# Eight sublayers without barriers: norms by pairs of tiles, and filler matmuls while TensorE waits

## The chip, the cores and the metric

The kernel runs on all 8 cores of one Trainium2 chip. The metric is the device time of one execution in microseconds, that of the slowest core. Each core computes on its own: there is no exchange between cores.

## The reference, cut to what matters

The model is a stack of four blocks on 4 sequences of 512 tokens of width 128 in float32. Each block has an attention and a feed-forward sublayer, and around each sublayer stands a "sandwich" of layer norms (no gain, no bias):

```
def _layernorm(x, axis=-1, eps=1e-05):
    m = jnp.mean(x, axis=axis, keepdims=True)
    v = jnp.var(x, axis=axis, keepdims=True)
    return (x - m) / jnp.sqrt(v + eps)

for sublayer in (differential attention, gated ffn, band attention, shared-expert ffn,
                 linear attention, expert ffn, causal attention, local transformer of 6 layers):
    x = x + _layernorm(sublayer(_layernorm(x)))
```

The loop is a summary; the sublayers are `diff_attention`, `gated_ffn`, `band_attention`, `shared_expert_ffn`, `linear_attention`, `expert_ffn`, `causal_attention` and `local_transformer` in the kernel.

## The kernel before, in words

Two cores share a sequence. Each holds all 512 tokens as `TILES` = 4 tiles of 128 tokens (tokens on partitions) for the first seven sublayers; for the last, each takes `WORK` = 3 of the 4 tiles. Everything between the sublayers stays in SBUF.

The program is written by hand, engine by engine, with semaphores. A sublayer is one stage, a `nc.Block()` in which each engine has its own program. The norm between two sublayers is a Block of its own. At the end of a Block all engines meet in a barrier and branch to the next; after each sublayer its semaphores are cleared on GpSimd and a second barrier follows (`nc.clear_and_free_semaphores(used)`, `nc.all_engine_barrier()`).

The `norm` between two sublayers works on one DVE chain. `row_statistics` takes mean and variance of all four tiles of the result (bn_stats, then bn_aggr); ScalarE makes 1/sqrt(var + eps) as Ln and Exp (`inverse_deviation`); `add_normed` adds the scaled result to `x`, giving `x1`; `row_statistics` runs on `x1`; ScalarE again; then DVE writes `xn`, TensorE transposes its four tiles, and ScalarE copies them by halves to `xnT`, the next sublayer's input. GpSimd meanwhile updates `x` (four TENSOR_SCALAR). `narrow_and_norm` does the same ahead of the local transformer, picks the 3 tiles and needs no transposes of its own. `final_residual` is the last norm.

Results of four sublayers come out of TensorE into PSUM (`core.y_ps`, all four tiles in bank 6), those of the other three are written by DVE to `core.y`. Linear attention begins with three memsets on GpSimd, for which its first matmuls wait (`S.zeroed`); causal attention begins with one, ahead of the products `ca_qz` on the same engine. All weights are loaded by SyncE: the first ones ahead of the first norm, the rest in `load_later`, which the first sublayer calls.

A float32 matmul of the program is two PE instructions in the trace (x8 where the program has four); a transpose is one.

Of the kernel before, what the change touches and what calls it, by code (L numbers as in the profile page):

```python
# [24 lines left out]
P = 128  # L25
# [8 lines left out]
WORK = 3  # L34
LN_EXP = "natural_log_exp_and_others"
# [26 lines left out]

def views(buf, parts):
# [18 lines left out]

def row_statistics(core, dve, src, tiles, done):

    for t in range(tiles):
        dve.bn_stats(core.bn[:, t], src[:, t])
    dve.drain()
    for t in range(tiles):
        last = dve.bn_aggr(core.mv[:, t], core.bn[:, t])  # L89
    last.then_inc(done, 1)  # L90


def inverse_deviation(core, act, tiles):

    act.activation(core.logs[:, 0:tiles], core.mv[:, 0:tiles, 1], ACT.Ln, bias=core.ln_eps[:])
    act.drain()  # L96
    return act.activation(core.rstd[:, 0:tiles], core.logs[:, 0:tiles], ACT.Exp, scale=-0.5)  # L97


def add_normed(core, dve, src, sems, turn):  # L100

    dve.wait_ge(sems.rstd_ready, turn + 1)
    for t in range(TILES):
        dve.scalar_tensor_tensor(out=core.x1[:, t], in0=src[:, t], scalar=core.rstd[:, t:t + 1], in1=core.x[:, t], op0=ALU.mult, op1=ALU.add)
    dve.tensor_tensor(core.shift[:], core.mv[:, :, 0], core.rstd[:], ALU.mult)
# [3 lines left out]
def norm(core, src):  # L109
# [7 lines left out]
    sems.turns += 1 if src is None else 2  # L117
    sems.calls += 1
    with nc.Block() as block:
        @block.vector  # L120
        def _(dve):
            x1, turn = core.x, t0
            if src is None:
                dve.wait_ge(core.x_loaded, 16)
            else:
                row_statistics(core, dve, src, TILES, sems.var_ready)
                add_normed(core, dve, src, sems, turn)
                x1, turn = core.x1, turn + 1
            row_statistics(core, dve, x1, TILES, sems.var_ready)
            dve.wait_ge(sems.rstd_ready, turn + 1)  # L130
            for t in range(TILES):
                dve.tensor_scalar(core.xn[:, t], x1[:, t], core.mv[:, t, 0:1], core.rstd[:, t:t + 1], ALU.subtract, ALU.mult).then_inc(sems.xn_ready, 1)  # L132

        @block.gpsimd
        def _(pool):
            if src is not None:

                pool.wait_ge(sems.var_ready, t0 + 2)
                for t in range(TILES):
                    pool.tensor_scalar(core.x[:, t], core.x1[:, t], core.shift[:, t:t + 1], None, ALU.subtract)  # L140

        @block.tensor
        def _(pe):
            if src is None:
                pe.wait_ge(core.tables_loaded[0], 16)
            for t in range(TILES):
                pe.wait_ge(sems.xn_ready, c0 * TILES + t + 1)
                pe.transpose(core.ps[:, t // 2, (t % 2) * P:(t % 2 + 1) * P], core.xn[:, t], core.ident[:]).then_inc(sems.turned, 1)  # L148

        @block.scalar  # L150
        def _(act):
            act.preload_act_table_set(LN_EXP)
            for turn in range(t0, sems.turns):
                act.wait_ge(sems.var_ready, turn + 1)
                inverse_deviation(core, act, TILES).then_inc(sems.rstd_ready, 1)
            for half in range(2):
                act.wait_ge(sems.turned, c0 * TILES + 2 * half + 2)
                act.copy(core.xnT[:, half * 2 * P:(half + 1) * 2 * P], core.ps[:, half, 0:2 * P])


def narrow_and_norm(core, src):
# [3 lines left out]
    t0 = sems.turns  # L165
    sems.turns += 2
# [2030 lines left out]
```

## Time and profile before

| | |
|---|---|
| Median of 3 runs | 828.0 us (827.07 to 828.9) |
| Profiled execution, its own time | 824.25 us |
| Spans of the eight cores in it | 812.6 to 821.8 us (core 3 the longest) |
| Granted TensorE clock, mean of each core | 0.901 to 0.912 |
| PE busy, page of the profile | 657.2 us (80%) |
| DVE, ACT, POOL busy | 495.6, 375.6, 220.4 us |
| HBM read | 26.38 MB |

Times are from the span's start. All rows below are of core 3. PE is TensorE's matmuls, PEld its weight loads, PEq its sequencer. A granted clock of 1.00 is 2.4 GHz, 0.50 is 1.2 GHz. In a timeline, "[0.64 <-ACT rstd L97]" says how long the engine sat idle ahead of the row and what ended that. A window whose clock is 0.50 lay wholly at the lower level.

### The profile page before, as it was taken

To read this page: it belongs to the slowest core of one execution; us is meant where nothing else is said; L and a number is where in the kernel's file an instruction comes from. 1 tells how busy PE (TensorE), PEld (TensorE's weight loads), DVE (VectorE), ACT (ScalarE), POOL (GpSimd) and SP (SyncE) were. 2 spreads that over 40 slices of the span, in tenths; PEclk is the share of its full clock that TensorE was granted. 3 is DMA by queue.
4 is the path that set the end of the run, shared out by engine and by line. 5 is a ranking of instruction groups with operands and counts; after the bars stand their busy time and mean duration, and the time that the engine had idled before them with its cause. 6 is when DMAs were issued, how large, how long until landed. Compare 5 with 4: busy or idle time off the path is not lost. (4 is left out here: it accounts for less than half of the span.)

```text
span 821.2 us, 20549 instructions; the slowest of 8 cores (812.6 to 821.8 us)
## 1 busy us (share of the span) xinstructions
PE 657.2 (80%) x8490; PEld 450.9 (55%) x8490; DVE 495.6 (60%) x1096; ACT 375.6 (46%) x686; POOL 220.4 (27%) x189
## 2 busy tenths in 40 slices
PE   4965542999859959993569798899989899899873
PEld 2333331888845636661236566666656666666673
DVE  4453444555545456765457677777767777777832
ACT  4642322544223236552235355555555555555532
POOL 3001112000010032100345445325445444444400
PEclk8777775999979979997689899999999999999986
DMA  6960000000000000000001302303221230310100
GB/s 187 331 221 1 0 0 1 2 1 1 1 1 0 1 0 1 2 1 1 0 20 28 108 22 85 108 21 80 72 63 28 85 102 20 91 24 15 28 15 10
DMA packets 9307, 36.53 MB, mean 44 GB/s; under 512 B 2048, under 2 KB 2560, under 8 KB 7296
## 3 DMA queue, kind: packets, MB, share of 16 engines
q1 hardware_dynamic: 9216, 35.24, 14.6%
q8 instruction: 67, 1.10, 0.6%
q14 instruction: 24, 0.20, 0.1%
HBM read 26.38 MB, written 0.20 MB: 32 GB/s over the span
## 5 line engine op out<-in xcount | busy, mean ns | idle before, releaser
L1474 POOL TENSOR_TENSOR lt_qb<-lt_qa,lt_qb 128x1024 f32<-128x1024 f32 x36 | 84.9, 2358 | 182.3 <-DVE lt_qb L1839 182.3
L1530 PE MATMUL ps<-w_layer,lt_xT 128*128 128x512 f32 x144 | 79.5, 661 | 5.2 <-ACT lt_xT L1708 4.3
L140 POOL TENSOR_SCALAR x<-x,shift 128x128 f32<-128x128 f32 x24 | 14.1, 603 | 257.1 <-DVE mv L89 257.1
L1479 POOL TENSOR_TENSOR lt_rot<-lt_qb,lt_rr 128x1024 f32<-128x1024 f32 x36 | 68.4, 1901 | 34.3 <-ACT lt_rr L228 30.7
L1819 DVE TENSOR_REDUCE lt_ss<-lt_sq 128x16 f32<-128x1024 f32 x36 | 43.7, 1215 | 37.9 <-ACT lt_sq L1715 37.9
L1715 ACT ACTIVATE lt_sq<-ps 128x1024 f32<-128x1024 f32 x36 | 36.9, 1025 | 61.7 <-PE ps L1530 61.7
L1540 PE MATMUL ps<-tables,lt_rot 128*128 128x128 f32 x288 | 41.1, 288 | 16.8 <-POOL lt_rot L1479 16.8
L1540 PEld LDWEIGHTS ps<-tables,lt_rot 128*128 128x128 f32 x288 | 34.4, 149 | 32.4 <-POOL lt_rot L1479 29.9
L148 PE MATMUL ps<-tables,xn 128*128 128x128 f32 x28 | 9.0, 465 | 53.0 <-DVE xn L132 53.0
L1839 DVE TENSOR_TENSOR lt_qb<-ps,lt_rope 128x512 f32<-128x512 f32 x72 | 46.0, 681 | 0.0
L1174 PE MATMUL ps<-ca_kT,ca_qz 128*128 128x384 f32 (+3 forms) x128 | 44.1, 448 | 0.9 <-POOL ca_qz L1163 0.9
L1836 DVE TENSOR_TENSOR lt_qa<-ps,lt_rope 128x1024 f32<-128x1024 f32 x36 | 43.9, 1220 | 0.0
L1246 ACT ACTIVATE ca_pr<-ps,ca_top 128x512 f32<-128x512 f32 (+3 forms) x64 | 31.2, 527 | 25.4 <-DVE ca_top L1271 24.8
L1552 PE MATMUL ps<-w_layer,lt_xT 128*64 128x512 f32 x144 | 41.3, 656 | 1.8 <-DVE lt_qT L1387 1.8
L1271 DVE TENSOR_REDUCE ca_top<-ps 128x1 f32<-128x512 f32 (+3 forms) x64 | 29.1, 486 | 21.5 <-PE ps L1177 20.7
L1584 PE MATMUL ps<-lt_kT,lt_qT 64*32 64x64 f32 (+1 forms) x2688 | 35.2, 217 | 8.5 <-issue 7.7
L1633 PE MATMUL ps<-w_layer,lt_attT 128*128 128x128 f32 x288 | 36.8, 281 | 5.4 <-ACT lt_attT L1760 5.4
L1633 PEld LDWEIGHTS ps<-w_layer,lt_attT 128*128 128x128 f32 x288 | 33.6, 192 | 9.4 <-ACT lt_attT L1760 9.4
L1584 PEld LDWEIGHTS ps<-lt_kT,lt_qT 64*32 64x32 f32 x2688 | 29.0, 106 | 17.8 <-issue 16.6
L1530 PEld LDWEIGHTS ps<-w_layer,lt_xT 128*128 128x128 f32 x144 | 25.8, 209 | 22.2 <-issue 14.5
L148 PEld LDWEIGHTS ps<-tables,xn 128*128 128x128 f32 x28 | 5.1, 182 | 56.4 <-DVE xn L132 48.2
L1610 PE MATMUL ps<-lt_vals,lt_prT 64*32 64x64 f32 x2304 | 32.0, 225 | 4.0 <-issue 4.0
(279 smaller groups left out, 1544.6 us busy)
## 6 DMA issues: line engine op xcount, KB each, us to landing
w_layer<-in_layers SPq DMA_DIRECT2D x6, 1600.0 KB, 9.0
w_layer<-in_layers SPq DMA_DIRECT2D x6, 1152.0 KB, 6.9
lt_vals<-lt_vals SPq DMA_DIRECT2D x36, 128.0 KB
lt_vals<-lt_vals SPq DMA_DIRECT2D x60, 64.0 KB
w_sublayer<-in_weights SPq DMA_DIRECT2D x1, 3076.0 KB, 27.4
w_sublayer<-in_weights SPq DMA_DIRECT2D x1, 2560.0 KB, 19.7
tables<-in_tables SPq DMA_DIRECT2D x1, 1681.0 KB, 11.6
w_sublayer<-in_weights SPq DMA_DIRECT2D x1, 576.0 KB, 5.3
```

What stands on the lines that cost most here:

```text
L1174: pe.matmul(ps[:, c, col:col + (t + 1) * P], qz[:, 2 * (pair % 2) + h, t * P:(t + 1) * P], kT[:, 0:(t + 1) * P], start=True, stop=False, s ...
L1474: pool.tensor_tensor(qb[:, c], qa[:, c], qb[:, c], ALU.add)
L1479: pool.tensor_tensor(rot[:, c].rearrange(heads, c=HD), qb[:, c].rearrange(heads, c=HD), rr[:, c].unsqueeze(2).broadcast_to([P, HEADS, HD]) ...
L1530: last = pe.matmul(ps[:, a, :], turned_input(n), weights(n).qkv[:, a * BANK:(a + 1) * BANK], start=True, stop=True)
L1540: last = pe.transpose(ps[:, 2 * c + p // 4, (p % 4) * P:(p % 4 + 1) * P], rot[:, c, p * P:(p + 1) * P], core.ident[:])
L1552: last = pe.matmul(ps[64 * odd:64 * odd + 64, pair, :], turned_input(n)[:, KEYS * pair:KEYS * (pair + 1)], weights(n).qkv[:, 2 * INNER + o ...
L1584: last = pe.matmul(ps[own:own + WIN, 4 + odd, p * KEYS + at:p * KEYS + at + keys.stop - keys.start], qT[h, n % 2, p, own:own + WIN], kT[h, ...
L1633: last = pe.matmul(ps[:, 6, 0:D], attT[:, p], weights(n).wo[:, p, :], start=(p == 0), stop=(p == PAIRS - 1))
L1715: act.activation(sq[:, c], ps[:, 2 * c:2 * c + 2, :].rearrange(flat), ACT.Square).then_inc((S.q_squared, S.k_squared)[c], 1)
L1819: dve.tensor_reduce(ss[:, c], sq[:, c].rearrange(heads, c=HD), AX_X, ALU.add)
L1836: dve.tensor_tensor(qa[:, c].rearrange(heads, c=HD), src, r[:, 2 * c, t].unsqueeze(1).broadcast_to([P, HEADS, HD]), ALU.mult)
L1839: last = dve.tensor_tensor(qb[:, c].rearrange(heads, c=HD)[:, :, a], src[:, :, o], r[:, 2 * c + 1, t, a].unsqueeze(1).broadcast_to([P, HEA ...
```

## The change

What it does:

- No Blocks, no barriers. `Stage` stands for the Block and writes each engine's instructions one behind the other, so that an engine goes on to the next stage by itself. Semaphores are cleared once, on GpSimd at the start of causal attention, and SyncE waits for that (`after_clearing`).
- New semaphores take the barriers' place: `xnT_ready` (`input_here`), `x_ready`, `zn_ready`, `constants_set`, and a `Result` with a `wait` for each tile.
- The norm works by `HALVES`, two pairs of tiles: statistics of pair A, of pair B, add A, statistics of A, add B, statistics of B, `xn` of A and of B. The result of four sublayers in PSUM is split over banks 6 and 7 by pair (`y_halves`) for three of them, with an increment for each tile; linear attention keeps one wait for all.
- The transposes of the norm write banks 4 and 5 and no longer 0 and 1. The router and the products of the first, fourth and sixth sublayer may begin with half of `xnT`.
- `keep_busy` multiplies the identity with the old `xnT` into a bank that nobody reads: in every norm 512 columns at once, 512 + 256 after pair A's statistics, 512 after those of its `x1`; seven in `narrow_and_norm` (one of them 256 columns); five of 512 in the first attention around the transposes of `rot`; four in the shared-expert ffn. Ahead of the first norm 8 products of the identity with itself run as soon as the first tables are there.

```diff
+def keep_busy(core, pe, columns, bank=0):
+
+    pe.matmul(core.ps[:, bank, 0:columns], core.ident[:], core.xnT[:, 0:columns], start=True, stop=True)
...
-    with nc.Block() as block:
+    block = core.stage
...
+            for pair in HALVES:
+                result.wait(dve, pair[-1])
+                row_statistics(core, dve, result.tile, pair, sems.var_ready)
+            if c0 > 1:
+                dve.wait_ge(sems.x_ready, c0 - 1)
+            x1 = core.x1
+        for pair in HALVES:
+            if result is not None:
+                turn += 1
+                dve.wait_ge(sems.rstd_ready, turn)
+                add_normed(core, dve, result.tile, pair)
+            row_statistics(core, dve, lambda t: x1[:, t], pair, sems.var_ready)
...
+            pe.wait_ge(core.tables_loaded[0], 16)
+            for _ in range(8):
+                pe.matmul(core.ps[:, 0, 0:P], core.ident[:], core.ident[:], start=True, stop=True)
+        else:
+            keep_busy(core, pe, BANK, result.spare)
+            pe.wait_ge(sems.var_ready, t0 + 1)
+            keep_busy(core, pe, BANK, result.spare)
+            keep_busy(core, pe, BANK // 2, result.spare)
+            pe.wait_ge(sems.var_ready, t0 + 3)
+            keep_busy(core, pe, BANK, result.spare)
...
             for t in range(TILES):
+                if t:
+                    keep_busy(core, pe, BANK, 4)
                 pe.wait_ge(S.rotated, t + 1)
...
+            for _ in range(2):
+                keep_busy(core, pe, BANK, 4)
             pe.wait_ge(S.qT_ready, 1)
...
+            core.clear_earlier()
+            pool.drain()
             pool.memset(vals[:], 1.0).then_inc(S.ones_set, 1)
...
-            nc.clear_and_free_semaphores(used)
-            used.clear()
-            nc.all_engine_barrier()
```

TensorE, from the last products of the first attention (into `ps`) to the first of the gated ffn. Before:

```order
L370 MATMUL ps<-w_sublayer,da_attT 128x128 [waits da_attT_ready]
L370 MATMUL ps<-w_sublayer,da_attT 128x128 x3
L249 UNCONDITIONAL_BRANCH
L142 UNCONDITIONAL_BRANCH [waits barrier_Pool_Activation_PE_DVE_SP_release]
L148 MATMUL ps<-tables,xn 128x128 [waits norm_xn_ready] x4
L119 UNCONDITIONAL_BRANCH
L496 UNCONDITIONAL_BRANCH [waits barrier_Pool_Activation_PE_DVE_SP_release]
L501 MATMUL ps<-xnT,gf_wf 128x512 [waits da_lam_sums] x6
```

After; L111 is `keep_busy`, L201 the transposes:

```order
L456 MATMUL ps<-w_sublayer,da_attT 128x128 [waits da_attT_ready]
L456 MATMUL ps<-w_sublayer,da_attT 128x128 x3
L111 MATMUL ps<-xnT,tables 128x512
L111 MATMUL ps<-xnT,tables 128x512 [waits norm_var_ready]
L111 MATMUL ps<-xnT,tables 128x256
L111 MATMUL ps<-xnT,tables 128x512 [waits norm_var_ready]
L201 MATMUL ps<-tables,xn 128x128 [waits norm_xn_ready] x4
L591 MATMUL ps<-xnT,gf_wf 128x512 [waits gf_weights_ready,norm_xnT_ready]
```

The two branches with their barriers are gone, and four fillers stand between the last product and the transposes.

VectorE in the norm behind the first attention, from the result in `ps` to `xn`. Before:

```order
L86 BN_STATS bn<-ps 128x6 x4
L89 BN_AGGR mv<-bn 128x2 x4
L104 SCALAR_TENSOR_TENSOR x<-ps,rstd,x 128x128 x4
L105 TENSOR_TENSOR shift<-mv,rstd 128x4
L86 BN_STATS bn<-x 128x6 x4
L89 BN_AGGR mv<-bn 128x2 x4
L132 TENSOR_SCALAR xn<-x,mv,rstd 128x128 x4
```

After, up to the statistics of the second pair of `x1`:

```order
L117 BN_STATS bn<-ps 128x6 x2
L120 BN_AGGR mv<-bn 128x2 x2
L117 BN_STATS bn<-ps 128x6 x2
L120 BN_AGGR mv<-bn 128x2 x2
L136 SCALAR_TENSOR_TENSOR x<-ps,rstd,x 128x128 x2
L137 TENSOR_TENSOR shift<-mv,rstd 128x2
L117 BN_STATS bn<-x 128x6 x2
L120 BN_AGGR mv<-bn 128x2 x2
L136 SCALAR_TENSOR_TENSOR x<-ps,rstd,x 128x128 x2
L137 TENSOR_TENSOR shift<-mv,rstd 128x2
L117 BN_STATS bn<-x 128x6 x2
L120 BN_AGGR mv<-bn 128x2 x2
```

The same operations now stand in pairs, so that one pair is on VectorE while ScalarE has the other's variance. The add of pair A comes behind both statistics.

GpSimd from the norm ahead of linear attention into it. Before:

```order
L140 TENSOR_SCALAR x<-x,shift 128x128 [waits norm_var_ready]
L140 TENSOR_SCALAR x<-x,shift 128x128 x3
L119 UNCONDITIONAL_BRANCH
L733 UNCONDITIONAL_BRANCH [waits barrier_Pool_Activation_PE_DVE_SP_gather]
L735 MEMSET la_qz 64x2x512
L737 MEMSET la_qz 64x2x512
L739 MEMSET la_vals 128x1040
```

After:

```order
L183 TENSOR_SCALAR x<-x,shift 128x128 [waits norm_var_ready]
L183 TENSOR_SCALAR x<-x,shift 128x128 x3
L848 MEMSET la_qz 64x2x512
L850 MEMSET la_qz 64x2x512
L852 MEMSET la_vals 128x1040
```

The three memsets stay behind the update of `x`; the barrier between them is gone.

## Rows read from the trace of the kernel before

**Rows 1.** Timeline, first stage boundary: start us, us, engine line op.
```profile
56.91 2.07 PE L370 MATMUL ps<-w_sublayer,da_attT 128*128 128x128 f32 x8 [0.67 <-ACT da_attT L405]
...
59.88 0.89 DVE L86 BATCH_NORM_STATS2 bn<-ps 128x6 f32<-128x128 f32 x4 [4.82 <-PEq L2070]
...
61.87 1.13 DVE L104 SCALAR_TENSOR_TENSOR x<-ps,rstd,x 128x128 f32<-128x128 f32 x4 [0.64 <-ACT rstd L97]
...
63.15 0.87 DVE L86 BATCH_NORM_STATS2 bn<-x 128x6 f32<-128x128 f32 x4
...
64.57 2.34 POOL L140 TENSOR_SCALAR x<-x,shift 128x128 f32<-128x128 f32 x4 [42.71 <-DVE mv L89]
...
65.11 1.32 DVE L132 TENSOR_SCALAR xn<-x,mv,rstd 128x128 f32<-128x128 f32 x4 [0.64 <-ACT rstd L97]
...
67.00 0.37 ACT L158 COPY xnT<-ps 128x256 f32<-128x256 f32 x1 [0.21 <-PE ps L148]
...
68.08 2.93 PE L501 MATMUL ps<-xnT,gf_wf 128*128 128x512 f32 x3 [1.12 <-DVE gf_wf L491]
```

**Rows 2.** Timeline, first row of the norm behind band attention.
```profile
110.14 0.87 DVE L86 BATCH_NORM_STATS2 bn<-y 128x6 f32<-128x128 f32 x4 [0.78 <-PEq L2070]
```

**Rows 3.** Windows of core 3: stretch, length, busy by engine, PEclk, DMA.
```profile
20.10:29.40 9.30, 9.28 (x48) 3.45 (x48) 1.72 (x5) 4.31 (x6) 1.76 (x2) 0.53 1.01 338
29.40:36.30 6.90, 6.33 (x72) 2.73 (x68) 4.00 (x8) 5.37 (x7) 0.00 (x0) 1.00 0.94 309
53.00:67.60 14.60, 5.34 (x20) 3.66 (x19) 6.07 (x28) 3.62 (x8) 2.34 (x4) 0.50 0.02 9
67.70:73.10 5.40, 5.02 (x6) 2.18 (x7) 1.44 (x4) 1.80 (x2) 0.00 (x0) 0.50 0.00 0
89.00:93.60 4.60, 4.57 (x9) 2.53 (x10) 0.69 (x1) 0.59 (x1) 0.00 (x0) 0.50 0.02 5
117.90:121.00 3.10, 3.08 (x7) 2.49 (x8) 0.09 (x1) 0.00 (x0) 0.00 (x0) 0.50 0.00 0
138.80:144.50 5.70, 5.69 (x15) 3.63 (x16) 1.27 (x2) 2.65 (x5) 0.00 (x0) 0.50 0.01 3
242.00:247.20 5.20, 5.20 (x12) 3.19 (x13) 2.50 (x22) 1.34 (x3) 0.00 (x0) 0.50 0.02 3
391.10:394.00 2.90, 2.84 (x4) 1.29 (x5) 0.00 (x0) 0.01 (x1) 0.75 (x3) 0.50 0.00 0
420.00:815.00 395.00, 347.13 (x6537) 241.85 (x6535) 276.56 (x453) 212.31 (x381) 163.53 (x116) 0.96 0.19 52
```

**Rows 4.** Timeline, start of linear attention.
```profile
135.61 0.94 POOL L735 MEMSET la_qz<- 64x1024 f32 x1 [0.71 <-POOLq L119]
...
138.81 2.04 PE L749 MATMUL ps<-xnT,w_sublayer 128*128 128x512 f32 x2 [3.86 <-POOL la_vals L739]
```

**Rows 5.** Timeline, start of causal attention.
```profile
297.57 1.80 POOL L1157 MEMSET ca_vals<- 128x2048 f32 x1 [0.71 <-POOLq L119]
...
300.38 4.03 POOL L1163 TENSOR_TENSOR ca_qz<-ca_qT,tables 128x512 f32<-128x512 f32 x4 [1.00 <-ACT ca_qT L1251]
```

**Rows 6.** Timeline, start of the local transformer.
```profile
386.90 0.20 ACT L97 ACTIVATE rstd<-logs 128x3 f32<-128x3 f32 x1
...
388.26 1.28 ACT L1791 ACT_TABLE_LOAD   x1 [1.15 <-PEq L174]
...
390.84 0.27 ACT L1708 COPY lt_xT<-ps 128x128 f32<-128x128 f32 x1
```

**Rows 7.** Timeline, the last norm.
```profile
816.09 0.68 DVE L86 BATCH_NORM_STATS2 bn<-z 128x6 f32<-128x128 f32 x3 [1.05 <-PEq L2070]
```

**Rows 8.** DMA issues, the first tables: size, us from issue to landing.
```profile
tables<-in_tables SPq DMA_DIRECT2D x1, 170.0 KB, 2.6
```

**Rows 9.** Timeline, first products of the kernel.
```profile
1.20 0.41 SPq L2054 DMA_DIRECT2D tables<-in_tables  x1
...
7.84 4.81 PE L344 MATMUL ps<-w_sublayer,xnT 128*128 128x384 f32 x8 [0.70 <-PEq L119]
```

More of the change, by code:

```diff
@@ L93, in inverse_deviation, with add_normed, norm @@
 def inverse_deviation(core, act, tiles):
-    act.activation(core.logs[:, 0:tiles], core.mv[:, 0:tiles, 1], ACT.Ln, bias=core.ln_eps[:])
+    a, b = tiles[0], tiles[-1] + 1
+    act.activation(core.logs[:, a:b], core.mv[:, a:b, 1], ACT.Ln, bias=core.ln_eps[:])
     act.drain()
[L97 to L105, printed above, removed]
+    return act.activation(core.rstd[:, a:b], core.logs[:, a:b], ACT.Exp, scale=-0.5)
+def add_normed(core, dve, src, tiles):
+    a, b = tiles[0], tiles[-1] + 1
+    for t in tiles:
+        dve.scalar_tensor_tensor(out=core.x1[:, t], in0=src(t), scalar=core.rstd[:, t:t + 1], in1=core.x[:, t], op0=ALU.mult, op1=ALU.add)
+    dve.tensor_tensor(core.shift[:, a:b], core.mv[:, a:b, 0], core.rstd[:, a:b], ALU.mult)
     dve.drain()
-def norm(core, src):
+def norm(core, result):
     nc = core.nc
@@ L116, in norm @@
     t0, c0 = sems.turns, sems.calls
-    sems.turns += 1 if src is None else 2
+    sems.turns += 2 if result is None else 4
     sems.calls += 1
-    with nc.Block() as block:
[L120 to L130, printed above, removed]
-            for t in range(TILES):
[L132 to L158, printed above, removed]
@@ new lines, in _ @@
+    @block.scalar
+    def _(act):
+        act.preload_act_table_set(LN_EXP)
+        if result is None:
+            act.wait_ge(core.constants_set, 1)
+        for turn in range(t0, sems.turns):
+            act.wait_ge(sems.var_ready, turn + 1)
+            inverse_deviation(core, act, HALVES[turn % 2]).then_inc(sems.rstd_ready, 1)
+        for half in range(2):
+            act.wait_ge(sems.turned, c0 * TILES + 2 * half + 2)
+            act.copy(core.xnT[:, half * 2 * P:(half + 1) * 2 * P], core.ps[:, 4 + half, 0:2 * P]).then_inc(sems.xnT_ready, 1)
@@ L163, in narrow_and_norm, with input_here @@
+def input_here(core, pe, half):
+    pe.wait_ge(core.norm.xnT_ready, 2 * (core.norm.calls - 1) + half + 1)
+def narrow_and_norm(core, result):
     nc = core.nc
     sems = core.norm
[L165 to L166 removed]
+    t0, c0 = sems.turns, sems.calls
+    sems.turns += 3
+    block = core.stage
     def pick(eng, dst, tiles):
@@ new lines, in _ @@
+    def _(dve):
+        for pair in HALVES:
+            result.wait(dve, pair[-1])
+            row_statistics(core, dve, result.tile, pair, sems.var_ready)
+        dve.wait_ge(sems.x_ready, c0 - 1)
+        for i, pair in enumerate(HALVES):
+            dve.wait_ge(sems.rstd_ready, t0 + i + 1)
+            add_normed(core, dve, result.tile, pair)
+        for t in range(TILES):
+            dve.tensor_scalar(core.x[:, t], core.x1[:, t], core.shift[:, t:t + 1], None, ALU.subtract)
+        dve.drain()
+        pick(dve, core.xw[:], core.x)
+        dve.drain()
+        row_statistics(core, dve, lambda t: core.xw[:, t], range(WORK), sems.var_ready)
+        dve.wait_ge(sems.rstd_ready, t0 + 3)
+        for u in range(WORK):
+            last = dve.tensor_scalar(core.z[:, u], core.xw[:, u], core.mv[:, u, 0:1], core.rstd[:, u:u + 1], ALU.subtract, ALU.mult)
+        last.then_inc(sems.zn_ready, 1)
```

236 lines of the change are left out of this document (161 added, 75 removed).

## The prediction

> **What bounds the kernel now.** I read the spans of the cores first, then the timeline at each stage boundary, then the granted clock in windows. No engine bounds the whole: the kernel is a chain of stages, and at each boundary one chain DVE, ACT, PE is all that runs. The reader should see three things.
>
> First, the boundary. The last products of the first attention end at 56.91 + 2.07 = 58.98; DVE begins statistics at 59.88, having waited for the barrier's release; the last copy of `xnT` ends at 67.37, and the next sublayer's first product starts at 68.08 [rows 1]. That is 9.1 us. The other boundaries repeat it: 0.8 to 0.9 ahead of the statistics (0.78 where DVE itself ends the stage [rows 2]), 7.49 for the norm, 0.3 behind it; together 8.6. The extra 0.4 of the first is DVE's weight conversion, which also waits behind the barrier.
>
> Second, what bounds a boundary is not always that chain. Linear attention's first product waits 3.86 us for GpSimd's memsets [rows 4]; causal attention's scores wait for `ca_qz`, which stands behind a memset of 1.80 on the same engine [rows 5]; the local transformer's first copy comes as two table loads of 1.28, queued from 388.26, end [rows 6].
>
> Third, the clock. In the norm after the first attention PE works 5.34 of 14.6 us and the clock is 0.50; the next sublayer's first 5 us are still at 0.50 with PE full. The same stands at the start of most stages, and in the first of the four score rounds of the first attention [rows 3].
>
> **The change, part by part.** Costs of the new norm come from [rows 1]. DVE sits idle for 0.64 ahead of 61.87, so from 61.23: four tiles' statistics take 61.23 - 59.88 = 1.35, a pair about 0.8, since starting and draining is paid again; Ln and Exp 0.64; the add of four tiles with `shift` 63.15 - 61.87 = 1.28, a pair 0.75; `xn` of four 1.32, a pair 0.66; the last transpose and copy end 67.37 - 66.43 = 0.94 behind the last `xn`. ScalarE's 0.64 now lies under the other pair's work everywhere, for both exchanges, so DVE runs through: 0.8 x 4 + 0.75 x 2 + 0.66 x 2 + 0.94, with some 0.1 of semaphore steps, is 7.1 where it was 7.49. That is little: the norm was mostly DVE work, and the pairs cost half of the wait they hide. Where pair A's result comes early (both sublayers that end in split PSUM banks ahead of a norm), its 0.8 lies under the last products: 6.3. The direct wait costs 0.06 in place of 0.8 to 0.9 in front, and 0.06 in place of 0.3 behind.
>
> Boundary by boundary, old minus new:
> 1. To gated ffn: 9.1 - (0.06 + 6.3 + 0.06) = 2.7. The conversion of the gate weights (0.3) ends before `xnT` does.
> 2. To band attention: 8.6 - 6.4 = 2.2.
> 3. To shared expert: 8.55 - 7.2 = 1.4, and 0.5 more because two tiles may start on half of `xnT`: 1.9.
> 4. To linear attention: GpSimd decides. `x` is updated once the fourth statistics are there, 4.8 after the start, for 2.34 [rows 1]; then the memsets until the product, 138.81 - 135.61 = 3.2 [rows 4]: 10.4 against 7.73 + 3.2 = 10.9; with the 0.78 in front, 1.3.
> 5. To expert ffn: 8.65 - 7.2, plus the half: 1.9.
> 6. To causal attention: GpSimd again, 4.8 + 2.34 + 1.80 = 9.0, and the clearing of semaphores, which no row shows alone. Its bounds are nothing and the 0.78 that the whole barrier with its clearing takes; I take 0.3, since the copy of a semaphore range is one instruction. `ca_qz` then starts at 9.3, against 7.49 + 0.25 + 300.38 - 297.57 = 10.55 now [rows 5]; with the front 2.0.
> 7. To the local transformer: the table loads follow ACT's Exp, which ended at 387.10, at once and no longer at 388.26: 1.16. The front gives 0.85, pair A under the products 0.8 and the hidden Exp of the first turn a little: 2.9.
> 8. The end: DVE's 1.05 ahead of the last statistics [rows 7] goes, and the table load moves under the ffn: 1.05.
> 9. The start: the 8 products are 16 instructions. At the low clock eight of this shape took 2.07 [rows 1], so 4.1 us from 1.20 + 2.6 = 3.8 [rows 8, 9] to 8.0, past the 5.6 at which `xn` is ready. The first products then start at 9.2 and not 7.84. If the clock has risen they take half of the 0.6 each of now (4.81 for 8), and the first rotated tile is some 0.4 late; else 1.3. I take -0.4.
>
> Sum without any clock: 15.5.
>
> **The clock.** Fillers cannot be late while the clock is high: 512 columns are two instructions of 0.43. At the low level L501 shows 0.98 for one alone and 0.85 in a row [rows 1], so the three blocks of fillers take 1.7, 2.6 and 1.7: in the 4.6 us between the products' end and the first `xn` they would delay the transposes by 1.4. If fillers hold the clock, the cold stretches fall to half where PE sets the pace: (5.02 + 4.57 + 3.08 + 5.20 + 2.84) / 2 = 10.4, the first score round 9.3 - 6.9 = 2.4, and 28 transposes about 0.9 in all: 13.7 [rows 3]. Linear attention's 5.69 is left out, because PE idles 3.5 us before it even now, with GpSimd's memsets ahead. Causal attention's products lie under GpSimd. How much of the 13.7 comes is the main unknown; bounds are 0 and 13.7 + 2.8. In the new norm PE works 0.85 + 1.28 + 0.85 + 1.2 = 4.2 of 6.4 us, against 5.34 of 14.6 with a low clock now and 6.33 of 6.90 with a high one [rows 3]. It is nearer the second, but its last 3 us hold only transposes. I take two thirds, 9.1; this is a choice, and no row of before decides it.
>
> The Trainium skill, TensorE: Matmul & The Clock Gate, Part 1, says that the moment at which the clock changes is not tied to the kernel and differs between runs. By that, some boundaries on some cores would fall back, and the slowest core gets the least; that is the third rival below.
>
> Sum: 15.5 + 9.1 = 24.6, so 824.25 - 24.6 = 799.6 in a profiled execution. The median before is 828.0, 1.0045 of the profiled one; that makes **803**.
>
> One rule speaks against term 7. Both loads of [rows 6] take 1.28, one behind the other. The Trainium skill, ScalarE: Activation LUTs, What ACT_TABLE_LOAD costs, puts a switch at 2.66 with its drain; two would then end 5.3 after the Exp, term 7 would be near 0.2 and the sum 21.9. The row has a duration for the same thing, so the sum goes by it.
>
> **Rivals.**
> - *The clock is held everywhere.* For it: the fillers stand in every gap, and between the shared expert's steps. Against: GpSimd's memsets. 15.5 + 13.7 = 29.2, or 32.0 with linear attention's 2.8; 824.25 less these is 795 and 792, and by the median 799 and 796. I call it 794 to 799. Chance 0.18.
> - *The main case*, between a third and nearly all of the clock term: 799 to 808. Chance 0.47.
> - *The fillers do not hold the clock.* For it: PE has nothing but transposes in the last 3 us of a norm. 15.5, less up to 1.4 at each of two or three boundaries where fillers are late (3.2): 12.3 to 15.5, by the median 812 and 815; with a third of the clock term 808. Chance 0.22.
> - *The start is late.* SyncE no longer waits for a barrier ahead of the later loads, so they compete with the first weights. Were x, tables and first weights each to land twice as late as the 2.6 of [rows 8], the first product would be 3 to 5 us late: 806 to 813. Against: they are first in the queue. Chance 0.04.
> - *Slower.* The local transformer, unchanged, has a mean clock of 0.96 over 395 us [rows 3]: 0.04 / 0.5 x 395 = 32 us at the low level, costing up to 16. Its start moves by some 23 us, and if the falls of the clock depend on where its steps lie, there may be more. To eat the 24.6 gained and 2 more takes 53 us more at the low level, a mean clock of 0.89. Against: no core is under 0.90 even over the whole program. From 0.89 down it decides, at 830 and more. Chance 0.09, 0.02 of it within 0.2% of before.
>
> **The numbers.** The range takes in the main case, most of the held clock and most of the unheld one: 795 to 816, leaving some 0.2 out. A measurement of this kernel can tell about 0.2% (1.7 us) from no change. Faster: 0.18 + 0.47 + 0.22 + 0.04 = 0.91; same 0.02; slower 0.07.
>
> **What would show it.** Timeline at the first boundary: statistics of pair B within 0.1 of the last product, `xnT` complete 6.4 behind it. Linear attention's first product behind GpSimd's memset, about 10.4 after the norm's start. The table loads right behind the Exp. Windows over each norm: clock 1.00 where the term holds, 0.50 where it does not, and then 0.85 for each product that follows. The first product near 9.2 and not 7.84. The prediction is wrong if DVE waits for ACT in the new norm, if the transposes start more than 5.4 behind the statistics, or if the local transformer's length changes by more than 4.

## The result and the profile after

The changed kernel took 811.42 us (median of 6 runs, 806.9 to 865.16), the kernel before 828.07 (6 runs, 827.07 to 828.9). The ratio of the two is 0.9752, with a 95% interval of 0.972 to 0.9784: 807.5 us on the scale of before. The ratio leaves out executions in which one die was slowed as a whole or more than the other, and the median does not, so the two differ, in some of the variants below by more than here. It is faster by 2.5%; the forecast was 803 with a range of 795 to 816.

The first view to open is the one of the cores. Span of each core of the profiled execution, and its mean granted clock:
```profile
core 0: 801.1 us, clock 0.928
core 1: 803.5 us, clock 0.924
core 2: 793.9 us, clock 0.947
core 3: 778.9 us, clock 0.964
core 4: 802.3 us, clock 0.928
core 5: 805.6 us, clock 0.924
core 6: 787.9 us, clock 0.959
core 7: 781.4 us, clock 0.960
```
Before, the eight cores lay within 812.6 to 821.8 us at 0.901 to 0.912. Now they are far apart. Cores 3 and 7 gained 43 and 31 us, cores 0 and 1 only 19 and 14, 4 and 5 only 18 and 10. The time is that of the slowest core, so most of what cores 3 and 7 gained does not reach it. A pattern in pairs (0 with 1, 4 with 5) is not made by the program, which is the same on all.

The windows tell where the pairs lose. Stretch, length, busy time of PE, PEld, DVE, ACT and POOL, then the granted clock, DMA share and GB/s; first core 5:
```profile
65.00:67.00 2.00, 2.00 (x6) 0.93 (x5) 0.89 (x2) 0.65 (x2) 0.00 (x0) 1.00 0.00 0
70.00:72.00 2.00, 2.00 (x17) 2.00 (x17) 0.58 (x3) 0.00 (x0) 0.00 (x0) 0.81 0.00 0
119.00:219.00 100.00, 95.20 (x530) 79.57 (x529) 44.43 (x105) 37.14 (x66) 5.15 (x7) 0.78 0.00 1
219.00:273.00 54.00, 47.48 (x224) 31.23 (x224) 25.66 (x97) 14.44 (x29) 2.44 (x4) 0.95 0.00 1
227.00:228.00 1.00, 1.00 (x11) 1.00 (x9) 1.00 (x3) 0.00 (x0) 0.00 (x0) 1.00 0.00 0
420.00:770.00 350.00, 321.35 (x6144) 223.70 (x6145) 262.74 (x425) 199.83 (x361) 158.30 (x112) 0.98 0.21 58
```
then core 3:
```profile
170.00:190.00 20.00, 20.00 (x149) 18.02 (x149) 11.35 (x28) 7.78 (x15) 0.00 (x0) 1.00 0.00 1
119.00:219.00 100.00, 94.02 (x626) 78.94 (x626) 52.83 (x137) 40.62 (x74) 0.90 (x3) 0.97 0.00 1
219.00:273.00 54.00, 50.35 (x215) 30.29 (x214) 29.61 (x105) 16.01 (x32) 3.80 (x7) 0.97 0.00 1
420.00:770.00 350.00, 317.45 (x6141) 225.14 (x6139) 255.87 (x422) 198.28 (x357) 148.09 (x103) 0.98 0.20 57
```
and core 0, of the same die as core 3:
```profile
170.00:190.00 20.00, 20.00 (x119) 17.41 (x118) 10.08 (x22) 8.59 (x15) 0.00 (x0) 0.81 0.00 1
```
Core 5 works at 1.00 until 67 us, then at 0.81, until it is back at 1.00 from 227 us; windows below 0.81 in between, as that of 0.78, hold a short fall to 0.50 as well. 0.81 is neither of the clock's two levels (0.50 is 1.2 GHz, 1.00 is 2.4 GHz), and in the profiled execution of before it does not occur. Core 3 has none of it, and the late windows of both read 0.98. Cores 0, 1 and 4 show the same 160 us as core 5; cores 2, 3, 6 and 7 do not. I call this stretch the cap. Inside linear attention it is worth 17 us: from its first product to that of the expert stage core 5 takes 117.2 us (125.70 to 242.88), core 3 100.2 (119.47 to 219.70), before it was 103.2.

The first boundary on core 3 answers to [rows 1]. Timeline: start us, us, engine, line, operation:
```profile
53.67 2.07 PE L456 MATMUL ps<-w_sublayer,da_attT 128*128 128x128 f32 x8 [0.68 <-ACT da_attT L490]
54.93 0.50 DVE L117 BATCH_NORM_STATS2 bn<-ps 128x6 f32<-128x128 f32 x2 [2.64 <-PE ps L456]
...
55.54 3.73 PE L111 MATMUL ps<-xnT,tables 128*128 128x512 f32 x8
...
55.78 0.49 DVE L117 BATCH_NORM_STATS2 bn<-ps 128x6 f32<-128x128 f32 x2
...
59.40 1.32 DVE L175 TENSOR_SCALAR xn<-x,mv,rstd 128x128 f32<-128x128 f32 x4
...
59.77 1.33 PE L201 MATMUL ps<-tables,xn 128*128 128x128 f32 x4 [0.50 <-DVE xn L175]
...
61.14 0.37 ACT L213 COPY xnT<-ps 128x256 f32<-128x256 f32 x1 [0.32 <-PE ps L201]
...
61.56 0.70 PE L591 MATMUL ps<-xnT,gf_wf 128*128 128x512 f32 x1 [0.46 <-ACT xnT L213]
```
Pair A's statistics start at 54.93, under the last products, which end at 55.74; pair B's follow at 55.78. The last `xnT` copy ends at 61.51, 5.8 behind the products, and the next product starts at 61.56. It was 9.1 from the last product to the next stage's first, and is 5.8. Twelve products of the gated ffn take 5.42, or 0.45 each, where the first three of before took 0.98 each. The fillers (L111) are what holds that clock: without them the same place is at 0.50, as the first experiment shows. Fewer words for the other places of the trace: the start of the kernel,
```profile
4.05 3.78 PE L191 MATMUL ps<-tables 128*128 128x128 f32 x16 [4.05 <-DMA tables<-in_tables]
...
8.82 1.55 PE L426 MATMUL ps<-w_sublayer,xnT 128*128 128x384 f32 x4
```
the start of linear attention (against [rows 4]),
```profile
113.84 2.35 POOL L183 TENSOR_SCALAR x<-x,shift 128x128 f32<-128x128 f32 x4 [11.21 <-DVE mv L120]
...
118.25 0.97 POOL L852 MEMSET la_vals<- 128x1040 f32 x1
...
119.47 2.04 PE L862 MATMUL ps<-xnT,w_sublayer 128*128 128x512 f32 x2 [3.97 <-POOL la_vals L852]
```
the local transformer's (against [rows 6]) and the end (against [rows 7]):
```profile
359.01 0.20 ACT L129 ACTIVATE rstd<-logs 128x3 f32<-128x3 f32 x1
359.24 1.28 ACT L1929 ACT_TABLE_LOAD   x1
...
361.82 0.27 ACT L1846 COPY lt_xT<-ps 128x128 f32<-128x128 f32 x1
```
```profile
773.38 0.29 DVE L2061 TENSOR_TENSOR z<-ps,lt_zb 128x128 f32<-128x128 f32 x1 [1.74 <-PE ps L1810]
773.76 0.68 DVE L117 BATCH_NORM_STATS2 bn<-z 128x6 f32<-128x128 f32 x3
```
The warm-up ends at 7.83 and puts off the transposes, so the first product comes at 8.82, 1 us later than before. Linear attention's product waits for GpSimd's third memset, as it did, and comes 10.25 behind the norm's first statistics at 109.22; 10.4 was forecast. The table load follows the Exp at once (359.24), and the last statistics start 0.09 behind the last result instead of 1.05.

### The profile page after: what moved, and what is told of

Same layout as the page of the kernel before. It is cut to its first block, busy times and chain, and to the rows that moved or that the text cites. A ratio compares the mean times of both kernels' runs of the same rounds, so it can differ in the third digit from the quotient of the medians.

```text
span 805.6 us, 20524 instructions; the slowest of 8 cores (778.9 to 805.6 us)
## 1 busy us (share of the span) xinstructions
PE 697.8 (87%) x8586; PEld 474.1 (59%) x8586; DVE 495.3 (61%) x1103; ACT 382.7 (48%) x714; POOL 221.0 (27%) x189
## 4 chain that ended last, share of the span: by engine, by line
PE 39%; issue 24%; ACT 13%; POOL 9%; DVE 8%; POOLq 5%; DVEq 2%; ACTq 0%
POOL lt_rot L1615 6%; PE ps L1304 4%; POOLq L1611 4%; PE ps L1667 3%; ACT L1922 3%; PE ps L893 2%; PE ps L1677 2%; PE ps L915 2%; PE ps L1315 2%; PE ps L872 2%; ACT L1934 2%; PE ps L917 2%; PE ps L1770 1%; ACT lt_pr L1889 1%; PE ps L1721 1%
## 5 line engine op out<-in xcount | busy, mean ns | idle before, releaser
L1667 PE MATMUL ps<-w_layer,lt_xT 128*128 128x512 f32 x144 | 76.5, 640 | 3.0 <-ACT lt_xT L1846 3.0
L1677 PE MATMUL ps<-tables,lt_rot 128*128 128x128 f32 x288 | 40.4, 286 | 15.5 <-POOL lt_rot L1615 15.4
L111 PE MATMUL ps<-xnT,tables 128*128 128x512 f32 (+1 forms) x80 | 40.9, 640 | 6.0 <-DVE mv L120 5.8
L1721 PEld LDWEIGHTS ps<-lt_kT,lt_qT 64*32 64x32 f32 x2688 | 28.8, 106 | 17.8 <-issue 16.7
L306 ACT ACTIVATE lt_sd<-lt_sd 128x1 f32<-128x1 f32 x18 | 3.6, 203 | 67.4 <-DVE lt_sd L2031 67.4
## 6 DMA issues: line engine op xcount, KB each, us to landing
tables<-in_tables SPq DMA_DIRECT2D x1, 1681.0 KB, 13.7
```

Of the source, the lines that this page charges most:

```text
L111: pe.matmul(core.ps[:, bank, 0:columns], core.ident[:], core.xnT[:, 0:columns], start=True, stop=True)
L1667: last = pe.matmul(ps[:, a, :], turned_input(n), weights(n).qkv[:, a * BANK:(a + 1) * BANK], start=True, stop=True)
L1677: last = pe.transpose(ps[:, 2 * c + p // 4, (p % 4) * P:(p % 4 + 1) * P], rot[:, c, p * P:(p + 1) * P], core.ident[:])
L1721: last = pe.matmul(ps[own:own + WIN, 4 + odd, p * KEYS + at:p * KEYS + at + keys.stop - keys.start], qT[h, n % 2, p, own:own + WIN], kT[h, ...
```

## The experiments

Two theories stood. *A*: the fillers hold the clock in the norms and bring on the cap, so on the slowest core they pay for themselves at best; what the kernel gained is structure (barriers, pairs). *B*: the cap comes of the shorter boundaries themselves, which leave the engines less rest, and without fillers the loss would only be larger. Eleven variants and one repetition were run; `...` marks what is left out of a diff. All medians are over 6 runs or more.

**No fillers.** In the kernel after, `keep_busy` does nothing, and the products ahead of the first norm go:

```diff
-    pe.matmul(core.ps[:, bank, 0:columns], core.ident[:], core.xnT[:, 0:columns], start=True, stop=True)
+    pass
...
-            for _ in range(8):
-                pe.matmul(core.ps[:, 0, 0:P], core.ident[:], core.ident[:], start=True, stop=True)
```

> The changed kernel without any filler matmul (none in the norms, the first attention, the shared expert, nor ahead of the first norm); barriers gone and pairs kept. Theory A (the stretch at a granted clock of 0.81 from 67 to 226 us on some cores comes from the fillers): no window at 0.81 on any core, all eight spans within 10 us of each other, and a gain of my structural sum, 15.5 us, so about 812. Rival B (0.81 comes with the missing barriers, because the cores' dense stretches now lie otherwise): 0.81 shows here too, some cores 15 to 25 us longer, 815 to 835.

Measured: 806.23 us, ratio 0.9719 (0.9686 to 0.9751). No core is at 0.81, and the spans are 793.6 to 803.0: that is what A said. The time is 6 below its 812; the account of the structure comes back to this. The kernel without the fillers is no slower than with them by these two ratios (0.9719 against 0.9752, intervals that overlap); the repetition below bears on this too. B falls. The first boundary of core 3 in this variant, the window of its norm first:
```profile
57.50:63.30 5.80, 1.39 (x4) 0.73 (x4) 5.34 (x25) 2.66 (x10) 2.07 (x3) 0.50 0.00 0
...
55.32 2.08 PE L454 MATMUL ps<-w_sublayer,da_attT 128*128 128x128 f32 x8 [0.67 <-ACT da_attT L488]
...
57.43 0.49 DVE L117 BATCH_NORM_STATS2 bn<-ps 128x6 f32<-128x128 f32 x2
...
61.05 1.32 DVE L175 TENSOR_SCALAR xn<-x,mv,rstd 128x128 f32<-128x128 f32 x4
...
62.94 0.37 ACT L211 COPY xnT<-ps 128x256 f32<-128x256 f32 x1 [0.32 <-PE ps L199]
...
63.36 2.93 PE L589 MATMUL ps<-xnT,gf_wf 128*128 128x512 f32 x3 [0.46 <-DVE gf_wf L578]
```
From the products' end at 57.40 to the first product it takes 5.96. The fillers, then, hardly shorten the chain of the norm (5.96 against 5.82); they shorten what runs before and behind it on PE. Over the variant without fillers, core 3 gained 11.8 us up to the local transformer's projections (362.14 against 373.93). It is the best of the four cores without the cap; their mean gains 8.9.

**The kernel after once more**, on the chip of the other runs.

> The changed kernel itself, unchanged, to see on how many cores and in how many executions the stretch at 0.81 comes. Theory A: in every execution at least two cores are 15 us or more above the shortest core, the slowest at 802 to 812. Theory C (0.81 was an accident of one execution): most executions have all cores within 10 us, at 780 to 790.

Measured: 810.41 us, ratio 0.9674 (0.9619 to 0.9729). Only the three fastest of its 8 executions count for the ratio. By the medians the kernel with fillers is 4.2 us slower than without (806.23), by the ratios 3.7 us faster (0.9719 against 0.9674), with intervals that overlap. In the 8 executions the slowest core took 797 to 863, and only the fastest, 796.91, had all eight cores together (780.7 to 795.6) with no pair that stands out. In the others one or more pairs or a die stand out, not the same each time: cores 0 and 1 at 819.8 and 828.6 in one, in which core 5 took 780.8. In the profiled execution cores 0 and 1 have the cap from 68 to 228 us and cores 4 and 5 from 13 to 173. By the clocks of the cores the cap is thus the usual case, and where it falls differs between executions.

**Fillers that multiply zeros:**

```diff
-    pe.matmul(core.ps[:, bank, 0:columns], core.ident[:], core.xnT[:, 0:columns], start=True, stop=True)
+    pe.matmul(core.ps[:, bank, 0:columns], core.ident[:], core.zeros[:, 0:columns], start=True, stop=True)
...
-                pe.matmul(core.ps[:, 0, 0:P], core.ident[:], core.ident[:], start=True, stop=True)
+                pe.matmul(core.ps[:, 0, 0:P], core.ident[:], core.zeros[:, 0:P], start=True, stop=True)
```

> All fillers kept in place and size, but they multiply the identity with a buffer of zeros instead of the old inputs. Theory A1 (0.81 follows what the fillers' data switch): no core at 0.81, the low stretches of 0.50 in the norms still gone, all cores near the 779 to 788 us of the untouched cores: 785 to 790. Theory A2 (0.81 follows TensorE being occupied, whatever the data): as the changed kernel, 805 to 812 with two to four cores near 800. Theory A3 (zeros do not count as work): clock 0.50 in the norms as without fillers, about 812.

Measured: 812.01 us, ratio 0.98 (0.9756 to 0.9844). The cap is there on cores 0, 1, 4 and 5 from 13 to 173 us, and on cores 4 and 5 a second time from 239 to 398 us; these two are the slowest (818.4 and 823.2 us). Windows of core 0:
```profile
20.00:170.00 150.00, 130.35 (x677) 77.89 (x676) 74.42 (x233) 63.62 (x117) 15.39 (x22) 0.78 0.20 68
174.00:234.00 60.00, 54.98 (x388) 47.04 (x386) 32.88 (x93) 21.77 (x43) 1.22 (x3) 1.00 0.00 1
```
That is answer A2: what the fillers multiply makes no difference that shows.

**The fillers alone, in the kernel before** (its barriers, its norm by four tiles):

```diff
+                keep_busy(core, pe, BANK, spare)
+                pe.wait_ge(sems.var_ready, t0 + 1)
+                keep_busy(core, pe, BANK, spare)
+                keep_busy(core, pe, BANK // 2, spare)
...
```

> The kernel before, with its barriers and its norms of four tiles, plus the same fillers at the same points (512 columns at once, 512 and 256 after the first statistics, 512 after those of x1). Theory A: the clock gain without the structural gain. Cores left at 1.00 gain 8 to 14 us (814 to 820); if fillers alone are enough for 0.81, some cores show it and the slowest gains little, 820 to 832. Rival B: no 0.81, about 816.

Measured: 834.98 us against 828.39, ratio 1.0002 (0.9957 to 1.0047). Six cores have the cap, all but 6 and 7; two of the eight rows of cores:
```profile
core 2: 830.8 us, clock 0.908
...
core 7: 813.1 us, clock 0.941
```
In this kernel too the fillers bring it on, with all the idle time that the barriers leave. That speaks against B a second time. Cores 6 and 7, without the cap, start the local transformer at 379 us, where they did at 391 and 388 before, so they gain from the fillers up to there; a longer local transformer (438 and 434 us, 428 and 425 before) takes it back, and why it is longer is open.

**The norms' fillers alone**, none at the start and none in the shared expert:

```diff
-            for _ in range(8):
-                pe.matmul(core.ps[:, 0, 0:P], core.ident[:], core.ident[:], start=True, stop=True)
...
-                    keep_busy(core, pe, BANK, 4)
...
-            keep_busy(core, pe, BANK, 7)
```

> The kernel after with the filling products of the norms alone (ahead of the first stage, inside the first attention and inside the shared expert there are none). The capped stretches (granted clock 0.81 for about 160 us on a pair of cores) began at 13, 67 and 239 us in the runs so far, so two theories stand. Theory 1: any stretch in which the cores of a die fill their waits at the same time can set it off, so the norms' fillers do it alone: 0.81 appears again, mostly from a norm at 67 us or later, and the time is 806 to 813 us. Theory 2: the dense start sets it off (warm-up, first attention): no core shows 0.81, every core gains what the unlimited cores gained from the norms' fillers, about 8 of 12 us below the kernel without fillers, and the time is 793 to 800 us.

Measured: 820.57 us, 797.44 to 823.26; it has no ratio. Both answers occur. The profiled execution has no core at 0.81, spans of 784.6 to 796.1, and 797.44 us in all: this is what the forecast's clock term would have brought. In the others pairs of cores take up to 822.0, with other cores down to 785 to 795. Read as the cap, theory 1 has it right that the norms' fillers suffice; its 806 to 813 was too low, and why this kernel loses more than the one with all fillers stays open.

**Fillers on 32 rows and 32 columns of the array:**

```diff
-    pe.matmul(core.ps[:, bank, 0:columns], core.ident[:], core.xnT[:, 0:columns], start=True, stop=True)
+    pe.matmul(core.ps[0:32, bank, 0:columns], core.ident[0:32, 0:32], core.xnT[0:32, 0:columns], start=True, stop=True)
...
```

> The kernel after with every filling product cut to 32 of the 128 rows and 32 of the 128 columns of the array, for the same number of moving columns, so that TensorE is occupied for as long. Theory 1: the limit follows how long TensorE is occupied: 0.81 appears as often as before, and the time is 807 to 813 us. Theory 2: it follows how much of the array works: no 0.81, and since the engine is as occupied as before the full clock is held in the norms as on the unlimited cores (779 to 788 us by core in the kernel after): 786 to 795 us. Theory 3: a small product counts neither for the limit nor for keeping the clock: clocks as in the kernel without fillers (0.91 to 0.92) and 804 to 809 us.

Measured: 806.67 us, ratio 0.9725 (0.9693 to 0.9756), all cores at 0.914 to 0.926 in the profiled execution and none at 0.81: theory 3. The products ahead of the first norm are cut in the same way, here and in the next variant. The window of the first norm on core 2:
```profile
60.00:67.80 7.80, 7.41 (x14) 1.93 (x12) 5.86 (x27) 2.72 (x10) 2.73 (x4) 0.50 0.00 0
67.90:73.50 5.60, 5.60 (x9) 2.46 (x10) 0.69 (x1) 1.91 (x3) 0.00 (x0) 0.68 0.00 0
```
PE is busy for 7.41 of 7.80 us, a larger share than on core 3 of the kernel after in its norm (4.69 of 5.70 us, at a clock of 0.92), and the clock is at its lower level all the same. The busy share that the profile shows does not tell whether fillers will work.

**Fillers on all rows and 64 columns:**

```diff
-    pe.matmul(core.ps[:, bank, 0:columns], core.ident[:], core.xnT[:, 0:columns], start=True, stop=True)
+    pe.matmul(core.ps[0:64, bank, 0:columns], core.ident[:, 0:64], core.xnT[:, 0:columns], start=True, stop=True)
...
```

> The kernel after with every filling product cut to all 128 rows and 64 of the 128 columns of the array (the 32 by 32 ones brought no 0.81 stretch and no clock: 806.7 us). Theory 1: what counts for the clock and for the limit is the same quantity, so half the array either gives both, with 0.81 stretches and 806 to 813 us, or neither, 804 to 808 us. Theory 2: the limit asks for more of the array than the clock does: full clock in the norms, no core at 0.81, all cores at 780 to 795 us, and 787 to 797 us in all.

Measured: 812.16 us, ratio 0.9808 (0.9737 to 0.9878). Cores 0 to 5 have the cap from 67 us, cores 6 and 7 from 369 us, and before that those two follow core 3 of the kernel after (linear attention's first product at 123 and 121 us, there 119.5). So both came together again: these fillers hold the clock and bring on the cap. Neither of the two sizes tried does one alone.

**Pairs undone**, without fillers and without barriers:

```diff
-HALVES = (range(0, 2), range(2, 4))
+HALVES = (range(0, 4),)
```

> The kernel without fillers and without barriers (806.2 us) whose norms take all four tiles at once again, as the kernel before did. The prediction puts the pairs at 0.4 us of a norm (7.1 against 7.5) and at up to 1.2 us where the first pair's statistics run beside the last products (four boundaries of seven): together 3 to 6 us, so 809 to 812 us. If the chain through ScalarE (two waits in place of one, four activations in place of two) eats that, it is 805 to 808 us, and all of the 22 us is the barriers' and the clearing's.

Measured: 817.24 us, ratio 0.9841 (0.9806 to 0.9877), 11 us more than with the pairs, where 3 to 6 were expected. The first boundary of core 4:
```profile
55.52 2.08 PE L447 MATMUL ps<-w_sublayer,da_attT 128*128 128x128 f32 x8 [0.68 <-ACT da_attT L481]
57.63 0.89 DVE L117 BATCH_NORM_STATS2 bn<-ps 128x6 f32<-128x128 f32 x4 [3.50 <-PE ps L447]
...
62.84 1.32 DVE L175 TENSOR_SCALAR xn<-x,mv,rstd 128x128 f32<-128x128 f32 x4 [0.64 <-ACT rstd L129]
...
64.73 0.37 ACT L207 COPY xnT<-ps 128x256 f32<-128x256 f32 x1 [0.20 <-PE ps L195]
...
65.15 2.07 PE L582 MATMUL ps<-xnT,gf_wf 128*128 128x512 f32 x2 [0.46 <-DVE gf_wf L571]
```
From the products' end at 57.60 to the last copy's end at 65.10 it takes 7.50, against 5.91 with pairs: 1.6 at this boundary. The mean of the eight cores at the start of the local transformer's projections is 382.0 with four tiles and 373.7 with pairs, so 8.3 of the 11 us lie ahead of it. The other 4 are in the local transformer, which this edit does not touch. The rest of the structure's gain, 12 us from 829.24 (the kernel before beside these runs) to 817.24, is that of the barriers and clearings.

**GpSimd's memsets ahead of its update of `x`**, without fillers, in linear and causal attention:

```diff
+            core.stage_over(pool)
...
+            core.update_x(pool)
...
-            (narrow_and_norm if k == 7 else norm)(core, result)
+            if k == 7:
+                narrow_and_norm(core, result)
+            else:
+                norm(core, result, k in (4, 6))
```

> The kernel without fillers (806.2 us) with GpSimd's memsets for the linear and the causal attention put ahead of its update of x. If the memsets decide when these two stages start, as the prediction's steps 4 and 6 have it, the first product of the linear attention comes some 2.5 to 3 us earlier after the norm's start and that of the causal attention some 1.5 to 2 us: 801 to 803 us. If the clock or the norm itself decides, under 1 us in all: 805 to 807 us.

Measured: 803.54 us, ratio 0.9676 (0.964 to 0.9711). On core 0 it takes 16.3 us from the shared expert's first product to linear attention's instead of 19.7: 3.4 gained, so GpSimd did decide there. From the expert stage's to causal attention's it takes 54.7 against 54.9: nothing to speak of, where 1.5 to 2 were expected. The two timelines at causal attention, first with early memsets (core 0), then without (core 0):
```profile
273.37 1.80 POOL L1290 MEMSET ca_vals<- 128x2048 f32 x1 [47.82 <-DVE mv L120]
...
281.44 0.60 ACT L1388 ACTIVATE ca_qT<-ps 128x512 f32<-128x512 f32 x1 [0.93 <-PE ps L1346]
...
282.12 3.04 POOL L1300 TENSOR_TENSOR ca_qz<-ca_qT,tables 128x512 f32<-128x512 f32 x3 [1.16 <-ACT ca_qT L1388]
```
```profile
283.93 1.80 POOL L1285 MEMSET ca_vals<- 128x2048 f32 x1 [0.83 <-issue]
...
285.16 0.60 ACT L1379 ACTIVATE ca_qT<-ps 128x512 f32<-128x512 f32 x1 [0.93 <-PE ps L1337]
...
285.84 3.03 POOL L1291 TENSOR_TENSOR ca_qz<-ca_qT,tables 128x512 f32<-128x512 f32 x3
```
Without fillers the memset ends at 285.73 and ACT's copy of `ca_qT` at 285.76: the two are level, and taking the memset away leaves the copy. `ca_qz` starts 2.8 behind the stage's first product in both.

**Where fillers can stand.** Three variants on the one with early memsets put fillers back in one place each, by a switch in `keep_busy`: at the start and in the first attention; in the norms of the first three boundaries; in those of the last three.

```diff
 def keep_busy(core, pe, columns, bank=0):
+    if not core.fill:
+        return
...
         for k, sublayer in enumerate(SUBLAYERS):
+            core.fill = k in (1, 2, 3)
```

> The kernel with early memsets and no fillers (803.5 us), with the filling products of the start put back: those ahead of the first stage and those inside the first attention. The 0.81 stretches began at 13, 67 and 239 us in the runs so far. If the dense start sets off those at 13 us, pairs of cores show 0.81 from there for some 160 us and the time is 810 to 820 us. If a norm's fillers are needed, no core shows it, the gated feed-forward starts 1.5 to 2 us earlier and the time is 800 to 803 us.

Measured: 811.62 us, ratio 0.9791 (0.9732 to 0.9849). The profiled execution (805.66) has no 0.81, in others pairs stand out (in one, cores 0 and 1 at 824.1 and 814.0, clock 0.880 and 0.898, where the rest has 0.913 to 0.918).

> The kernel with early memsets and no fillers (803.5 us), with the norms' fillers at the first three boundaries alone (ahead of the gated feed-forward, the band attention and the shared expert). Unlimited cores gained some 5 to 6 us there. If these fillers can set off the 0.81 stretch that began at 67 us: 813 to 822 us with it, in most executions. If it takes the dense start besides: no 0.81 and 797 to 800 us.

Measured: 801.41 us, ratio 0.9677 (0.9621 to 0.9733). The profiled execution has no 0.81; in one of six a pair stands out (cores 2 and 3 at 812.0 and 810.6, clock 0.891 and 0.893).

> The kernel with early memsets and no fillers (803.5 us), with the norms' fillers at the last three boundaries alone (ahead of the expert feed-forward, the causal attention and the local transformer). Unlimited cores gained 3.8 us there up to the start of the local transformer. If these can set off the stretch that began at 239 us: 810 to 820 us. If not, this is a gain without the limit: 798 to 801 us, below both kernels and every variant so far.

Measured: 810.05 us, ratio 0.9781 (0.973 to 0.9831). Again none in the profile (803.72), and in one other a pair stands out (cores 0 and 1 at 809.5 and 809.6, clock 0.913, where the other pair of the die has 0.934 and 0.942). The variant is slower than early memsets alone (0.9781 against 0.9676, intervals apart), and one such execution does not account for it; the rest stays open.

No place owns the cap, as far as the cores' mean clocks tell. Take how far the clocks of a die's two pairs lie apart. In 39 executions of the kernel before beside these runs it is 0.018 at most, and 0.012 in the 25 of the four variants without full or half fillers (none, small, four tiles, early memsets). It is more in 5 of 6 executions with the norms' fillers alone, 4 of 6 with those of the start, 1 of 6 with the early norms' and 1 of 6 with the late norms'. That these pairs are capped is not shown by windows: of these four sets only executions without 0.81 were profiled. The early norms' set costs the least, and with it the time is level with early memsets and no fillers (0.9677 and 0.9676). These two are the best versions found, at 803.5 and 801.4 us, below the changed kernel and the one before.

## Why the prediction held, and where it failed

The time is inside the range, and the forecast of 803 is 4.5 us below the ratio's 807.5. That it came so near is luck: two errors cancelled. Structure gave more than was summed, and the clock term, forecast at 9.1, gave nothing that is sure on the slowest core.

**Structure, 15.5.** Without fillers the kernel gains 2.8%, 23 us; between the profiled executions it is 20.0 (824.25 to 804.26). By the first products of core 3 in the variant without fillers, old minus new, step by step:

| step | predicted | measured |
|---|---|---|
| 1, to gated ffn | 2.7 | 4.5 |
| 2, to band attention | 2.2 | 2.4 |
| 3, to shared expert | 1.9 | 2.8 |
| 4, to linear attention | 1.3 | 1.2 |
| 5, to expert ffn | 1.9 | 2.6 |
| 6, to causal attention | 2.0 | 0.7 |
| 7, to the local transformer's projections | 2.9 | 2.8 |
| 8, the end | 1.05 | 1.0 |

A measured step holds the stage ahead of the boundary too. Step 1's boundary itself gave 9.1 - 5.96 = 3.1; the rest lies in the first attention, whose low-clock stretch falls elsewhere. Steps 5 and 6 belong together, since the expert stage may start on half of `xnT` but needs the rest soon: 3.3 against 3.9. The mis-sized term was the norm: with an early pair A it takes 5.9, not 6.3, and 6.7 without it (272.50 to 279.20 at causal attention in the variant with early memsets), not 7.1, as the six steps of pairs ahead of `xn` take 4.45 together (272.50 to 276.95) and not 4.7. The boundary without pairs takes 7.50, so pairs give some 0.4 more at each of the seven boundaries than was summed. (Three sublayers end in split banks, not two as the prediction's text has it; its steps 1, 2 and 7 count all three.)

The steps measured sum to 18.0, the start adds 0.2. The remaining 5 us of core 3 lie in the local transformer, which no edit touches: from its projections to the end core 3 takes 430.6 us before and 424.4 without fillers, 1.0 of it step 8. But cores differ by as much within one kernel (422 to 431 before, 420 to 428 without fillers). The mean of the eight cores is 426.8 before and 424.2 without fillers, so little more than step 8 is left; the boundaries with the start give 17.8 by the mean (391.5 to 373.7).

In the changed kernel itself the same part of core 3 takes 416.8, 13.8 less than before, and the mean of the cores 420.1, 6.7 less. The clock of core 3 reads 0.98 there, and 0.96 before; why it is higher where no filler stands is open. The prediction called itself wrong from a change of 4 there, and by that mark it was. Its other two signs did not come: at the first boundary DVE runs through the new norm, and the transposes start 4.8 behind the statistics (59.77 and 54.93).

Step 4's mechanism, GpSimd deciding, is shown by early memsets (3.4 us). Step 6 named GpSimd too, and there it was no more than level with ACT. Step 7's table loads came as said, two of 1.28 in a row behind the Exp: the first starts at 359.24, and the copy behind both at 361.82.

**The start, -0.4.** The warm-up took 3.78, from 4.05 to 7.83, about as forecast (3.8 to 8.0), and the first product came at 8.82. Against 7.64 without the warm-up that is 1.2 late. The eight first products then take 2.84 instead of 4.81, but this gives nothing back at once, since TensorE waits for GpSimd's rotated tile next: its first transpose there starts at 13.85, against 12.91 before and 12.74 without the warm-up. So the start costs 0.9 and not 0.4.

**The clock, 9.1.** As far as the engine's two levels go, the size was right. At the start of the local transformer's projections the four cores without the cap stand at 364.8 on the mean, where the eight cores without fillers stand at 373.7: 8.9 gained. Core 3 gained most, 11.8 of the 13.7 possible, and its norms read 0.92 and more but for those ahead of linear attention (0.74 from 108 to 122 us) and the expert stage (0.87 from 216 to 222 us).

What failed is the sentence "How much of the 13.7 comes is the main unknown; bounds are 0 and 13.7 + 2.8": the lower bound left out that holding the clock can have a price of its own. The four capped cores start the projections at 383.6 on the mean, 18.8 behind the other four and 9.9 behind the cores without fillers. On the slowest core the term is 804.26 - 806.9 = -2.6 in the profiled executions, 806.23 - 810.41 = -4.2 by the medians of the runs on one chip and +3.7 by their ratios, where +9.1 was forecast; its sign is not settled. None of the rivals had this mechanism. The forecast that some cores would fall back to the lower level and the slowest get the least pointed the right way for the wrong reason.

The Trainium skill, TensorE: Matmul & The Clock Gate, Part 1, knows this third state. It tells of a limiter of peak current that takes a die to 13/16 of the clock once three of its cores run dense products. The 0.81 here agrees with 13/16. Its extent does not, and here the measurement decides: the rows of after show core 0 at 0.81 and core 3 of the same die at 1.00 from 170 to 190 us, PE full on both, with the same program on all. By the same part of the Trainium skill, all-zero operands do not set the limiter off. The fillers with a moving operand of zeros had the cap as often; the kernel's own products kept their data, so this speaks only of what the fillers add. That a limit of current is the cause here is not shown by any run.

## What to carry to other kernels

Products that are there to hold TensorE's clock can cost as much as they bring when all cores run them (here 9 us gained on four cores, 10 lost on the other four): read the clock of every core, over several executions, and judge by the slowest. Take the structural gain first (here, by the medians, barriers 12 us, pairs of tiles 11 us, memsets moved 3 us), and measure the fillers as a change of their own. A norm between stages is a chain of small operations, and what counts is how much of it lies under the products before it.

## What the runs showed of the hardware

- The granted clock has stretches at 0.81, each 158 to 160 us long, on pairs of neighbouring cores (0 and 1, 2 and 3, 4 and 5, 6 and 7), from 13, 67 to 71, 239 or 369 us in the executions profiled; one pair had two of them. All five profiled executions with fillers in every place and on all rows of the array have them, that of the kernel before with fillers added among them. The profiled executions of the kernel before, of the four variants whose fillers were none or small, and of the four with fillers in some places only do not. What sets a stretch off at these moments, and why in pairs, was not found.
- With fillers on 32 rows and 32 columns the clock was 0.50 while PE was busy for 7.41 of 7.80 us.
- Filler products of 512 columns on the full array took 3.73 us for eight instructions (0.47 each), nearly the same as real ones at that clock (5.42 for twelve, 0.45 each).
